# Splitting four squares around an attention step, and swapping two VectorE jobs

## The diff under test

In step 3 ScalarE computed all four squares of the second query half ahead of the output's and the probabilities' evacuations. Now two of the four stay there and the other two come behind the evacuations and behind the new keys' upper half. On VectorE, in step 3, the lower half of the new keys now comes ahead of the second query half's rotation instead of behind it.

```diff
-                def squares(n, i):
+                def squares(n, i, heads=None):
...
-                    for h in range(nh):
+                    for h in heads or range(nh):
...
 # ScalarE's step
-                    if j in (1, 2, 3) and not last:
+                    if j in (1, 2) and not last:
                         slot(n, j - 1, n + 1)
+                    if j == 3 and not last:
+                        squares(n + 1, 2, range(HR // 2))
                     if not (first and j == 0):
                         o_evac(n if j > 0 else n - 1, m - 1, (j - 1) % J)
...
                     if j in (3, 4, 5) and not last:
                         slot(n, j, n + 1)
+                    if j == 3 and not last:
+                        squares(n + 1, 2, range(HR // 2, HR))
...
 # VectorE's step
-                    if j in (1, 2, 3) and not last:
+                    if j in (1, 2) and not last:
                         slot(n, j - 1, n + 1)
                     if j in (3, 4, 5) and not last:
                         slot(n, j, n + 1)
+                    if j == 3 and not last:
+                        slot(n, j - 1, n + 1)
```

## The program it belongs to

```
x = x.reshape(4..., 512)                 # layer 3: queries of 32 heads, keys and values of 8 heads
q = rope(rmsnorm(x @ Wq.T, q_norm_w))    # rmsnorm: t * rsqrt(mean(t*t) + 1e-6) * w, per head of 128
k = rope(rmsnorm(x @ Wk.T, k_norm_w));  v = x @ Wv.T
k_all = concat(k_cache[block_table], k); v_all = concat(v_cache[block_table], v)   # 512 + 32 rows
probs = softmax(mask(q @ k_all.T / sqrt(128)))
x = x + ffn((probs @ v_all) @ Wo.T)
```

## Where the time went without the edit

| what | value |
| --- | --- |
| median of 3 runs | 2869.04 us (2866.93 to 2869.76) |
| profiled execution | 2875.16 us, its span 2873.4 us |
| TensorE (PE) busy | 2681.7 us, 93% of the span |
| ScalarE (ACT) busy | 2075.7 us, 72% |
| VectorE (DVE) busy | 2034.3 us, 71% |
| GpSimd (POOL) busy | 1246.1 us, 43% |
| squares (L1165), 640 of them | 177.6 us, mean 278 ns |
| probabilities' low half (L1279), 512 | 464.1 us, mean 906 ns |

### One profiled run, no edit

The page is one execution under the profiler, slowest core; times in us unless marked ns, Lnnn a source line. Parts: engine busy times, 40 slices in busy tenths (PEclk is TensorE's granted clock), DMA queues, the critical chain, the costliest instruction groups (busy, mean ns, idle before and its releaser), DMA issues. The chain is left out here.

```text
span 2873.4 us, 85665 instructions
## 1 busy us (share of the span) xinstructions
PE 2681.7 (93%) x27372; PEld 1812.2 (63%) x27372; DVE 2034.3 (71%) x5492; ACT 2075.7 (72%) x5558; POOL 1246.1 (43%) x1731
## 2 busy tenths in 40 slices
PE   1888889699999999999999999999999999999999
PEld 1444454466666666666666666666666666666664
DVE  5767667577777777777777777777777777777774
ACT  4545545577777777777777777777777777777773
POOL 3030110554444445544444444455555555555532
PEclk8999999899999999999999999999999999999999
DMA  6656656433333343433333444333334433333333
GB/s 205 197 187 211 197 162 210 164 122 122 125 127 122 120 164 122 148 122 124 128 122 109 170 137 138 120 120 120 120 121 164 150 123 127 126 121 121 120 127 121
DMA packets 112276, 406.63 MB, mean 142 GB/s; under 512 B 18099, under 2 KB 42995, under 8 KB 78579
## 3 DMA queue, kind: packets, MB, share of 16 engines
q0 software_dynamic: 38288, 273.17, 28.0%
q1 hardware_dynamic: 73954, 133.05, 13.9%
HBM read 350.07 MB, written 47.71 MB: 138 GB/s over the span
## 5 line engine op out<-in xcount | busy, mean ns | idle before, releaser
L1279 DVE SCALAR_TENSOR_TENSOR PH<-SS,st,PH 128x544 f16<-128x544 f32 x512 | 464.1, 906 | 1.3 <-ACT PH L1193 1.3
L1193 ACT ACTIVATE PH<-SS,st 128x544 f16<-128x544 f32 x512 | 382.7, 747 | 69.9 <-DVE st L1275 61.9
L111 PE MATMUL bank<-PT,KV 128*128 128x128 f16 x2048 | 371.2, 220 | 38.8 <-ACT PT L1200 38.8
L1266 DVE COPY SS<-SN 128x32 f32<-128x32 f32 x512 | 124.6, 243 | 386.1 <-PE bank L113 365.3
L1151 ACT ACTIVATE SS<-SS,st 128x544 f32<-128x544 f32 x512 | 388.4, 759 | 0.0
L1267 DVE CUSTOM_DVE_ANT_0 SS<-bank,MK,mnew 128x512 f32<-128x512 f32 x512 | 381.1, 744 | 0.0
L1451 PEld LDWEIGHTS bank<-ident,PH 128*128 128x128 f16 x4096 | 293.2, 98 | 124.7 <-issue 12.3
L113 PE MATMUL bank<-PT,KV 128*128 128x128 f16 x2048 | 370.5, 219 | 0.0
L112 PE MATMUL bank<-PT,KV 128*128 128x128 f16 x2048 | 370.4, 219 | 0.0
L1199 ACT ACTIVATE PT<-bank 128x512 f32<-128x512 f32 x512 | 303.2, 592 | 71.8 <-PE bank L1452 71.6
L1053 POOL DMA_INDIRECT KV<-kv_split,ic x256 | 298.7, 1167 | 107.7 <-issue 77.3
(11 more groups left out here) (275 smaller groups left out, 7570.0 us busy)
## 6 DMA issues: line engine op xcount, KB each, us to landing
wqkv<-in_bulk SPq DMA_DIRECT2D x72, 512.0 KB, 4.2
w_split<-wqkv SPq DMA_DIRECT2D x80, 256.0 KB
kv_split<-wqkv SPq DMA_DIRECT2D x128, 128.0 KB
wqkv<-w_split SPq DMA_DIRECT2D x24, 512.0 KB, 4.5
WO<-w_split SPq DMA_DIRECT2D x16, 512.0 KB, 5.7
VN<-VH SPq DMA_DIRECT2D x256, 32.0 KB, 1.8
YT<-in_x SPq DMA_DIRECT2D x4, 1024.0 KB, 7.6
KV<-kv_split,ic POOLq DMA_INDIRECT x256, 5.9
```

Source lines behind the costliest of these rows:

```text
L111: pe.matmul(psum, left(0), right(0), start=first, stop=False, skip_group_check=True)
L1193: act.activation(PH[:, j % 2, 0, :], SS[:, j % 2, :], ACT.Copy, scale=st[:, j % 2, 4:5]).then_inc(s["ph_hi"], 1)
L1279: dve.scalar_tensor_tensor(PH[:, j % 2, 1, :], SS[:, j % 2, :], st[:, j % 2, 4:5], PH[:, j % 2, 0, :], ALU.mult, ALU.subtract).then_inc(s[ ...
```

## A guess before measuring

It took TensorE to bound the kernel where the change acts, its only regular wait being for ScalarE's evacuation of the transposed probabilities. 63 tiles x (-0.25 + 0.25 + 0.1) = about 6 us gave 2875 us, 8 times in 10 between 2855 and 2897.

## Measured

The edit hardly moved the run time (+0.5%).

The changed kernel takes 2883.32 us (median of 5 runs, 2881.2 to 2885.76) against 2869.04 us before (5 runs, 2866.93 to 2871.5): the ratio is 1.005, 95% interval 1.0037 to 1.0062. It is slower, by 14 us.

The account below looks back on a forecast made before the run.

Parts of the forecast that it names:

- Its balance: Per tile, TensorE gains 0.25 us at step 4, waits 0.25 us at step 5 and loses 0.1 us by step 6.
- the further loss: VectorE's split beside GpSimd's addition ends later; a delay of up to 0.4 us reaches step 6, counted as 0.1 us.
- three terms: Per tile: -0.25 us between steps 3 and 4, +0.25 us at step 5, +0.1 us at step 6, over 63 tiles.
- The gain it named: Between steps 3 and 4, ScalarE's evacuation begins sooner, so about 0.25 us of TensorE's 0.48 us idle goes.
- The first loss it named: At step 5 TensorE waits about 0.25 us for ScalarE's evacuation, held up by VectorE's late step 4 sums.
- the sums' delay: The rotation ends about 0.8 us later, step 4's sums stand behind it, and all of it reaches ScalarE's next evacuation.
- the probabilities' lead over TensorE before the change: The evacuation after step 4's sums was ready about 0.55 us before TensorE needed it.
- TensorE's earlier arrival: TensorE comes 0.25 us earlier to the evacuation it needs at step 5.
- VectorE's lateness: VectorE's split, 1.88 us beside GpSimd's addition with 0.23 us idle behind, ends later; up to 0.4 us reaches step 6.
- The way out that it named: If VectorE no longer stands still beside GpSimd, steps 5 and 6 absorb the delay; 0.25 us stays, about 2854 us.

## Looking back

### Why the prediction was right, and what it had not seen

It forecast a slightly slower kernel, 2875 us in a range of 2855 to 2897, and gave slower a chance of 0.41; 2883.32 us was measured, against 2869.04 us before. Its balance was a gain in step 4 that step 5 gives back, and a small further loss. The balance is right and the further loss comes from where it looked for it, but it named the wrong operation there, and two of its three terms came near the truth partly by luck.

**The gain it named is there.** With two squares fewer ahead of it, ScalarE evacuates step 3's probabilities right behind the transposes, and TensorE begins step 4's weighing 0.57 us after the transposes of the new keys instead of 0.88. The prediction had about 0.25 us for this; it was 0.30.

**The first loss it named is there, and was undersized.** The rotation on VectorE comes later, step 4's sums stand behind it, and ScalarE waits 0.87 us for them instead of 0.39. Step 5's weighing then starts 5.16 us behind the transposes of the new keys, before 5.11: about 0.35 us is given back, where the prediction had 0.25. It had put the sums' delay at 0.8 us, the probabilities' lead over TensorE before the change at 0.55, and TensorE's earlier arrival at 0.25. By these figures TensorE would have waited 0.8 - (0.55 - 0.25) = 0.50 us; the 0.25 that it wrote leaves out that TensorE comes earlier. The delay was 0.83 (the probabilities' upper half starts 3.70 us behind the transposes, before 2.87). The lead in the trace before was about 0.78 us: ScalarE ended the evacuation at 1597.67 us and the weighing started at 1598.51, less 0.06 us for the hand-over, which is what lies between the two in the changed kernel, where TensorE does wait. That gives 0.83 - (0.78 - 0.30) = 0.35 us. So the lead was put too small and the subtraction left a term out, and the two slips nearly cancelled: that is luck.

**The further loss was undersized too, and the operation behind it was another.** The prediction let VectorE's lateness, up to 0.4 us, reach step 6 and counted 0.1 us of it, a share that it did not work out. TensorE loses 0.05 us more at step 5's turning of the probabilities, which the prediction did not count, and 0.1 us more at step 6's scores of the new keys. The scores wait for the second query half. VectorE's reciprocal in step 5 comes 0.29 us later, so ScalarE is late with the upper half of those queries (1604.49 us, 9.11 behind the transposes, instead of 1602.33, 8.93), and VectorE's lower half follows it. So the path is the one that it named, and that 0.1 lies near 0.15 is luck. The prediction took it that the low half of the probabilities would go on being the operation that lasts long beside GpSimd's addition (1.88 us before). It is not: it takes 0.77 us now, and the small copy three operations ahead of it takes 1.19 us instead of 0.18. Before, the copy was over 0.8 us ahead of the addition, and scoring and output were through about when it began; now both wait behind the copy.

**The way out that it named does not hold in the form it had.** It said that the kernel would end at 2854 us if the moved rotation landed so that VectorE's operations no longer stand still. With GpSimd's addition in that rotation cut from 512 to 2 columns, and so no standstill, the changed kernel took 2872.85 us: the late sums still give the gain back. With one square behind instead of two, so that the sums come 0.4 us earlier, and with the whole addition, it took 2882.57 us: the low half still comes late. With both it took 2849.32 us. Neither repair alone brings the gain through; only both do.

**The main cause, as the runs show it:** the kernel is 14 us slower, 0.2 us in each prepared tile, because the change makes the second query half's rotation start later on VectorE (2.06 us behind the transposes of the new keys instead of 0.90), and everything that VectorE does in step 4 comes behind it. That has two consequences side by side in step 5, each of them enough to swallow the 0.30 us: the sums are late for ScalarE's evacuation, and the copy falls into GpSimd's addition, so that the low half of the probabilities is late for TensorE. The late sums alone (two squares behind, addition of 2 columns) put step 5's weighing at 5.16 us behind the transposes, after 5.11 before; the late low half alone (one square behind, whole addition) leaves the weighing at 4.81 but puts the turning of the probabilities at 6.67, after 6.59 before. The table gives the time of the kernel and, from its trace, the median time of a tile. The kernel before took 2869.04 us beside the changed kernel and 2870.63 to 2871.26 us beside the others:

| | whole addition | addition of 2 columns |
| --- | --- | --- |
| kernel before | 2869.04 to 2871.26 us, a tile 35.37 | 2865.93 us, a tile 35.33 |
| two squares behind (the change) | 2883.32 us, a tile 35.57 | 2872.85 us, a tile 35.46 |
| one square behind, sums in time | 2882.57 us, a tile 35.55 | 2849.32 us, a tile 35.06 |

With the whole addition it hardly matters whether the sums are late, since the low half ends just as late either way (6.45 and 6.43 us behind the transposes). With the short addition the late sums alone make 23.5 us (2872.85 - 2849.32). The short addition also ends GpSimd's norm of that half about a microsecond earlier. In the kernel before, where the copy takes 0.18 us either way, all that gave 5 us; and of the 0.49 us a tile that it gives with one square behind, 0.38 is there at the turning, which does not wait for that norm.

**The two halves of the change do not add up.** VectorE's new order alone, with all four squares ahead, took 2898.88 us: the keys' lower half waits 0.63 us for ScalarE, the rotation behind it starts 1.05 us later than before, and nothing is won in step 4. The split of the squares alone took 2905.46 us: the keys' lower half comes behind the late rotation, and TensorE stands 0.76 us ahead of the output projection, which waits for it. Together they cost 14 us, because the new order takes away the wait that the split makes, and the split wins the 0.30 us that pays for part of the rest.

The Trainium skill, page "SBUF — State Buffer", section "Who interferes with whom", says that VectorE and GpSimd share one pair of ports, that a copy in a two-port mode, or an operation with two inputs in SBUF against a GpSimd operation that reads SBUF, contends for it, and that one of the two holds the pair for its whole instruction while the other stands still. The trace agrees, as far as durations can tell: the copy takes 1.19 us beside the addition and 0.18 us without, the low half (inputs in SS and PH, both in SBUF) took 1.88 us beside it before and 0.77 us elsewhere, and the scoring, which has one of its inputs in a bank, took 0.75 us beside GpSimd's multiplication of 1.06 us and 0.74 us elsewhere. No run shows the ports or the copy's mode themselves.

### What to carry to other kernels

Moving work off one engine's critical stretch is paid by whoever waits for that work: follow the wait through to the engine that uses it next, and then follow everything that stands behind it in program order. Where VectorE and GpSimd run side by side, look at which operation falls beside which, not only at their sum: the same standstill of about a microsecond cost little on the last operation of a step (the kernel before gained 5 us when the addition was cut short) and held up TensorE on the first. And when taking away the wait that seems to explain a loss changes nothing, look for a second one that ends at the same place, and take away both.

### What the runs showed of the hardware

VectorE's copy of 128 x 32 elements took 0.18 us in one place and 0.85 to 1.59 us beside GpSimd's addition of 128 x 512; in all five kernels with the late rotation and the whole addition it ends 0.04 to 0.05 us after the addition, wherever it began (medians). In three of them its record starts ahead of the addition (1597.48 against 1597.72 with one square behind), early enough to be over before it, and yet it lasts until the addition's end. GpSimd was then at the end of issuing a gather, but it is not the gather that holds the copy: with one square behind and the addition of 2 columns the copy lies at the same place, beside the last 0.2 us of the gather (1581.27 us; the gather from 1580.40 for 1.07), and takes 0.18 us. So the starts of the records do not tell which of two operations holds the other up.

TensorE's listed waits for the evacuation fell by 7 us (38.8 to 31.4) while the kernel grew by 14 us: the starts of the same matmuls within a tile told what the list of waits did not.
